# A decoder layer's 16 batches in a software pipeline: new orders and lags for all five queues

## The chip, the cores and the metric

The kernel runs on one core of a Trainium2 chip. The metric is device time in microseconds (us). Names of engines: PE is TensorE, DVE is VectorE, ACT is ScalarE, POOL is GpSimd, SP is SyncE, which here only issues DMAs. PSUM has eight banks of 128 x 512 float32, named bank0 to bank7.

## The reference, cut to what matters

```python
x = x + attn(layernorm(x), wq, bq, wk, bk, wv, bv, wo, bo)           # 16 heads of 16
x = x + xattn(layernorm(x), ctx, ctx, Wq, bq, Wk, bk, Wv, bv, Wo, bo)  # cross attention, see below
x = x + moe(layernorm(x), Wr, br, W1, W2, Ws1, Ws2)                  # 32 experts, 6 a token, + shared
```

x is (16, 128, 256) float32: 16 batches of 128 tokens. Both attentions take a softmax of q k^T * scale and multiply by v, then a projection. The cross attention treats the 128 tokens as the features: x and the context are transposed, so that 256 columns are the rows of its queries and keys, with 16 heads of 8 features. The expert layer routes each token (sigmoid of the logits, four of eight groups by the sum of their two best, six experts among these, weights normalised), and adds relu(x W1^T)^2 W2^T of each expert by its weight, and a shared one that is computed as two more experts.

## The kernel before, in words

Each of the 16 batches b goes through a chain of steps: layer norm 1 (ln1s, ln1a, ln1b), xT (transpose), qk 0 to 3 and v (projections), q_rows and k_rows (DMAs that lay q and k out in high and low parts), p1 0 to 3 (scores for the maximum, four heads each), mT and max (the maximum as rows), p2 0 to 3 (scores again, transposed, for the exponential on ACT), pv 0 to 3 (times v), norm, attnT, wo, layer norm 2, xqk and xv (projections of the cross attention), x_rows, x1c 0 to 15 (cross scores of one head for the maximum), xmT, xmax, x2c 0 to 15 (cross scores again, for the exponential), xpv 0 to 3 (times v, four heads each), xnorm 0 and 1, xattnT, y, layer norm 3, x3T, logits, gates 0 to 15 (sixteen small dependent pieces of the routing on DVE), root 0 to 3 (a power on POOL), gT. After the batches come 34 experts in pairs with all tokens at once, in two halves of 1024 tokens; they have their own loops. Two batches' routing (LATE = 2) is done within the experts.

ORDER gives for each engine one turn: a list of steps, each with a lag. In turn t, step `name n @lag` is done for batch t - lag, if there is one. There are 20 turns. An engine works through its list in this order and waits on semaphores for what a step needs; a turn of one engine needs not lie at the same time as that turn of another. `has` and `turns` unroll the lists. `fill_of`, `KINDS` and `RING` derive the PSUM banks from PE's order: three banks for the scores whose maximum DVE takes (p1, x1c), two for the scores that ACT exponentiates (p2, x2c), one for pv and xpv, one (A) for x3T, xT, v, norm, wo, xnorm 0, gT, xattnT, xv, and one (Bk) for mT, logits, qk, attnT, xnorm 1, xqk, xmT, y. `bank_free` makes PE wait until the fill before in the same bank was read.

A head of the cross attention has 8 features in three parts and some rows for the maximum: 32 rows. Four heads lie under one another in XQK, so head n's matmuls use rows 32 (n mod 4) to 32 (n mod 4) + 31, one quarter of the array's rows (L907, L916):

```python
slot, g, at = bank_of[name, n, b], n // 4, slice(n % 4 * 32, n % 4 * 32 + 32)
for qt in range(NX):
    mm = pe.matmul(score_ring[slot][:, qt * D:(qt + 1) * D], r(XQK[side][at, g, 0, qt * P:(qt + 1) * P]), ...)
```

Lines by step: PE p1 L886, p2 L897, x1c L907, x2c L916, xT L923, qk L930, v L937, mT L942, pv L951, norm L959, attnT L965, wo L971, xqk L977 and L978, xv L983, xmT L990, xpv L1001, xnorm L1009, xattnT L1015, y L1020, x3T L1025, logits L1031, gT L1036; experts L1058 and L1070. DVE: qk L712, p1 L720, x1c L732, mT L741, wo L762, xqk L768, xmT L775, xrsum L781, xnorm L786, y L791. ACT: qk L513, mT L523, p2 L529, x2c L536, pv L541, xpv L545, xqk L551, xmT L556, x3T L572. POOL: layer norms L421 and L423, qk L429, x3T L439 and L441, root L449. In the kernel below, the functions are those that read ORDER and that it drives.

Of the kernel before, what the change touches and what calls it, by code (L numbers as in the profile page):

```python
# [19 lines left out]

ORDER = {
    "PE": """
    x1c 1 @3, x2c 3 @4, x1c 2 @3, x2c 4 @4, v @1, mT @2, x2c 5 @4, x1c 3 @3, x1c 4 @3, x2c 6 @4, x1c 5 @3, x2c 7 @4,
    xpv 0 @4, xpv 1 @4, p2 0 @2, p2 1 @2, qk 0 @1, qk 1 @1, p2 2 @2, p2 3 @2, qk 2 @1, qk 3 @1, pv 0 @2, pv 1 @2,
    pv 2 @2, pv 3 @2, x1c 6 @3, x1c 7 @3, x1c 8 @3, norm @2, x1c 9 @3, x1c 10 @3, x2c 8 @4, x2c 9 @4, attnT @2,
    x2c 10 @4, x1c 11 @3, x2c 11 @4, wo @2, x2c 12 @4, x1c 12 @3, x1c 13 @3, x2c 13 @4, x1c 14 @3, x2c 14 @4,
    x1c 15 @3, x2c 15 @4, xqk @2, gT @6, xpv 2 @4, xpv 3 @4, xv @3, xmT @3, p1 0 @1, xnorm 0 @4, p1 1 @1, xnorm 1 @4,
    x3T @5, p1 2 @1, p1 3 @1, logits @5, xattnT @4, x2c 0 @3, x2c 1 @3, y @4, xT @0, x2c 2 @3, x1c 0 @2
    """,
    "DVE": """  # L30
    mT @2, ln3s @5, x1c 3 @3, gates 7 @6, x1c 4 @3, gates 8 @6, gates 9 @6, gates 10 @6, x1c 5 @3, gates 11 @6,
    gates 12 @6, ln3a @5, ln1s @0, gates 13 @6, gates 14 @6, gates 15 @6, qk @1, ln3b @5, x1c 6 @3, x1c 7 @3,
    rsum @2, norm @2, x1c 8 @3, x1c 9 @3, attnT @2, x1c 10 @3, x1c 11 @3, ln1a @0, wo @2, ln2s @2, ln2a @2,
    x1c 12 @3, ln2b @2, x1c 13 @3, x1c 14 @3, ln1b @0, xqk @2, x1c 15 @3, xmT @3, xrsum 0 @4, xnorm 0 @4, p1 0 @1,
    xrsum 1 @4, xnorm 1 @4, p1 1 @1, logits @5, p1 2 @1, gates 0 @5, gates 1 @5, p1 3 @1, gates 2 @5, gates 3 @5,
    x1c 0 @2, y @4, x1c 1 @2, gates 4 @5, x1c 2 @2, gates 5 @5, gates 6 @5
    """,
    "ACT": """
    qk @1, pv @2, x2c 8 @4, x2c 9 @4, x2c 10 @4, x2c 11 @4, x2c 12 @4, x2c 13 @4, x2c 14 @4, x2c 15 @4, xqk @2,
    gT @6, xpv 3 @4, xv @3, xmT @3, x3T @5, xattnT @4, logits @5, x2c 0 @3, x2c 1 @3, xT @0, x2c 2 @3, x2c 3 @3,  # L40
    x2c 4 @3, mT @1, x2c 5 @3, x2c 6 @3, x2c 7 @3, v @0, p2 0 @1, p2 1 @1, xpv 1 @3, p2 2 @1, p2 3 @1
    """,
    "Pool": """
    root 1 @6, qk @1, root 2 @6, x_bo @2, root 3 @6, ln2a @2, ln1a @0, x3T @5, ln3a @4, root 0 @5
    """,
    "SP": """
    xmax @3, xv @3, x_reset @2, gT @6, max @1, k_rows @0, q_rows @0, x_rows @1
    """,
}

# [1122 lines left out]
```

## Time and profile before

| | us |
|---|---|
| median of 3 runs | 982.18 |
| lowest, highest run | 975.3, 982.5 |
| the profiled execution | 973.75 |
| its span, first to last instruction | 971.4 |
| busy: PE, weight load, DVE, ACT, POOL | 887.3, 700.8, 579.4, 423.2, 350.7 |

The span is that of the profiled execution; its device time is 2.35 us more. Matmuls overlap, and a busy PE isn't a PE at its peak. The granted clock is given as a share of 2.4 GHz: 1.00 or 0.50 at a time, and means between over a stretch.

### The profile page before, as it was taken

Reading aid. Unit: us, or ns where it says so; the run is one execution under the profiler, and the core shown is the slowest. Engines: PE = TensorE matmul, PEld = TensorE weight load, DVE = VectorE, ACT = ScalarE, POOL = GpSimd, SP = SyncE. Lnnn points to the kernel's source line nnn. Section 1 sums busy time; section 2 is a strip of 40 time slices with the busy share of each in tenths; the row PEclk is TensorE's granted clock in tenths of the full one; section 3 lists DMA queues with packets and bytes.
Section 4 is the critical chain, followed back from the end, with each engine's and each line's share of the span. In section 5 each row is a group of like instructions: output and inputs, shape, how many; then the busy total and the mean of one; then the engine's idle time right before and its main releaser. Section 6 shows DMA issues by size and latency. Waiting matters only on the chain.

```text
span 971.4 us, 19152 instructions
## 1 busy us (share of the span) xinstructions
PE 887.3 (91%) x6400; PEld 700.8 (72%) x6400; DVE 579.4 (60%) x1376; ACT 423.2 (44%) x833; POOL 350.7 (36%) x512
## 2 busy tenths in 40 slices
PE   2677999999999999999998989999999999999997
PEld 1555666666666676766665568987989889999996
DVE  4256768777787767777666335545544555454554
ACT  1122545555555555555454524434344343444432
POOL 4010114324443244422433414544544333343341
PEclk8557978987789777887767699999999999999999
DMA  7112221122211221212202024333334454444342
GB/s 211 25 49 73 74 67 42 54 65 74 67 43 44 75 75 45 60 49 75 76 2 80 3 78 131 130 130 130 131 130 130 142 170 152 136 149 138 130 130 97
DMA packets 62226, 88.89 MB, mean 92 GB/s; under 512 B 7297, under 2 KB 42321, under 8 KB 62161
## 3 DMA queue, kind: packets, MB, share of 16 engines
q1 hardware_dynamic: 62128, 88.03, 29.6%
q8 instruction: 38, 0.62, 0.3%
q14 instruction: 28, 0.22, 0.1%
q0 software_dynamic: 32, 0.02, 0.0%
HBM read 59.23 MB, written 2.38 MB: 63 GB/s over the span
## 4 chain that ended last, share of the span: by engine, by line
PE 80%; DVE 7%; ACT 6%; issue 4%; DMA 2%; SPq 1%; POOL 0%; DVEq 0%; ACTq 0%; POOLq 0%
PE bank L1070 20%; PE bank L1058 19%; PE bank L916 8%; PE bank L1001 8%; ACT xprobs L536 4%; PE bank L971 3%; PE bank L886 3%; PE bank L930 3%; PE bank L907 2%; PE bank L897 2%; DVE xnegmax L732 2%; PE bank L937 2%; PE bank L977 2%; PE bank L1009 2%; PE bank L978 1%
## 5 line engine op out<-in xcount | busy, mean ns | idle before, releaser
L1070 PE MATMUL bank<-Q,K 128*128 128x256 f32 x1088 | 201.7, 283 | 4.8 <-DVE XQK L830 4.7
L807 DVE SCALAR_TENSOR_TENSOR xprobs<-bank,probs 128x512 f32<-128x512 f32 x136 | 93.8, 690 | 171.9 <-PE bank L1058 160.7
L1070 PEld LDWEIGHTS bank<-Q,K 128*128 128x128 f32 x1088 | 177.6, 191 | 18.5 <-issue 5.3
L536 ACT ACTIVATE xprobs<-bank 128x512 f32<-128x512 f32 x256 | 143.8, 596 | 80.7 <-PE bank L916 76.3
L732 DVE TENSOR_REDUCE xnegmax<-bank 128x2 f32<-128x512 f32 x256 | 167.8, 681 | 16.7 <-PE bank L907 15.8
L586 ACT ACTIVATE K<-xprobs 128x512 fp32r<-128x512 f32 x136 | 86.1, 633 | 204.5 <-DVE xprobs L807 204.4
L1070 PE MATMUL bank<-Q,XQK 128*128 128x256 f32 x544 | 153.9, 283 | 0.0
L1058 PE MATMUL bank<-x_hi,Q 128*128 128x512 f32 x544 | 149.7, 396 | 3.9 <-DVE logits L796 1.1
L916 PE MATMUL bank<-XQK 32*128 32x256 f32 x512 | 119.1, 382 | 14.6 <-ACT xprobs L536 12.7
L464 POOL CAST Q<-w_sb 128x256 fp32r<-128x256 f32 x136 | 54.6, 402 | 211.8 <-PE bank L1070 206.3
L916 PEld LDWEIGHTS bank<-XQK 32*128 32x128 f32 x512 | 81.2, 233 | 52.5 <-ACT xprobs L536 31.6
L830 DVE TENSOR_TENSOR XQK<-xprobs,K 128x512 fp32r<-128x512 f32 x136 | 109.7, 807 | 10.1 <-ACT xprobs L587 10.1
L1058 PEld LDWEIGHTS bank<-x_hi,Q 128*128 128x128 f32 x544 | 93.5, 190 | 17.9 <-issue 3.5
L449 POOL TENSOR_TENSOR root_gates<-gates,exponents 128x8 f32<-128x8 f32 x64 | 105.3, 1654 | 2.7 <-DVE gates L683 2.6
L466 POOL TENSOR_TENSOR Q<-w_sb,Q 128x256 fp32r<-128x256 f32 x136 | 100.1, 736 | 10.9
L1070 PEld LDWEIGHTS bank<-Q,XQK 128*128 128x128 f32 x544 | 103.8, 191 | 0.0
L907 PE MATMUL bank<-XQK 32*128 32x256 f32 x512 | 94.4, 379 | 4.6 <-DVE xnegmax L732 2.7
L1058 PE MATMUL bank<-x_lo,Q 128*128 128x512 f32 x272 | 84.3, 391 | 0.0
L587 ACT ACTIVATE xprobs<-xprobs 128x512 f32<-128x512 f32 x136 | 83.7, 615 | 0.0
L1001 PE MATMUL bank<-xprobs,XV 128*32 128x256 f32 x1024 | 83.2, 482 | 0.0
L907 PEld LDWEIGHTS bank<-XQK 32*128 32x128 f32 x512 | 62.5, 224 | 16.4 <-DVE xnegmax L732 8.8
L421 POOL TENSOR_SCALAR var_eps<-mean_var 128x1 f32<-128x1 f32 x48 | 10.6, 221 | 176.1 <-DVE mean_var L703 176.0
(127 smaller groups left out, 1116.3 us busy)
## 6 DMA issues: line engine op xcount, KB each, us to landing
probs<-gates_dram SPq DMA_DIRECT2D x68, 512.0 KB, 3.7
w_sb<-experts SPq DMA_DIRECT2D x68, 256.0 KB, 2.7
XQK<-xqk_parts SPq DMA_DIRECT2D x48, 256.0 KB, 2.5
K<-qk_hi SPq DMA_DIRECT2D x32, 128.0 KB, 3.6
Q<-qk_hi SPq DMA_DIRECT2D x64, 64.0 KB, 3.4
ctx<-ctx_in SPq DMA_DIRECT2D x16, 128.0 KB, 2.1
K<-qk_lo SPq DMA_DIRECT2D x16, 128.0 KB, 3.3
Q<-qk_lo SPq DMA_DIRECT2D x32, 64.0 KB, 2.7
```

The costliest lines, as they stand in the source:

```text
L449: nc.gpsimd.tensor_tensor(root_gates[:, at], gates[:, at], exponents[:, at], ALU.pow).then_inc(root_done, 1)
L466: nc.gpsimd.tensor_tensor(w_lo[side][:, at].bitcast(F32R), w_sb[side][:, at], w_hi[side][:, at], ALU.subtract).then_inc(split_done, 1)
L536: nc.scalar.activation(xprobs[:, :, n, :], exp_ring[slot][:].rearrange("p (k t) -> p k t", k=NX), ACT.Exp, scale=XSCALE).then_inc(x2c_done, 1)
L586: nc.scalar.activation(act2_hi[u].bitcast(F32R), act1[u], ACT.Square).then_inc(act2_hi_done, 1)
L732: nc.vector.tensor_reduce(xnegmax[:, :, at], scores, AX.X, ALU.max, negate=True).then_inc(x1c_max, 1)
L807: nc.vector.scalar_tensor_tensor(out=act1[u], in0=bank[4 + u][:], scalar=0.0, in1=groot[side][:, blk, :], op0=ALU.max, op1=ALU.mult).then_ ...
L830: nc.vector.tensor_tensor(act2_lo[u].bitcast(F32R), act2[u], act2_hi[u], ALU.subtract).then_inc(act2_split, 1)
L907: mm = pe.matmul(score_ring[slot][:, qt * D:(qt + 1) * D], r(XQK[side][at, g, 0, qt * P:(qt + 1) * P]), r(XQK[side][at, g, 1, :]), start=T ...
L916: mm = pe.matmul(exp_ring[slot][:, kt * D:(kt + 1) * D], r(XQK[side][at, g, 1, kt * P:(kt + 1) * P]), r(XQK[side][at, g, 0, :]), start=Tru ...
L1001: mm = pe.matmul(pv_bank[32 * j:32 * j + 32, (n % 2) * D:(n % 2 + 1) * D], XV1[side][:, kt, h, :], xprobs[:, kt, h, :], start=(kt == 0), s ...
L1058: mm = pe.matmul(bank[4 + u][:], r(w[side][:, c, :]), r(xs[:, c, at:at + 512]), start=(i == 0), stop=(i == len(parts) - 1))
L1070: mm = pe.matmul(bank[tile // 2][:, (tile % 2) * D:(tile % 2 + 1) * D], r(a[u][:, t * P:(t + 1) * P]), r(w[side][:, 2:4, :]), start=False, ...
```

## The change

ORDER is replaced. The same steps are in it, each once per turn and engine; only their places and lags differ, and with them the assignment of PSUM banks that is derived from PE's list. No instruction of any step is changed, and nothing in the experts' loops.

```diff
 ORDER = {
     "PE": """
-    x1c 1 @3, x2c 3 @4, x1c 2 @3, x2c 4 @4, v @1, mT @2, x2c 5 @4, x1c 3 @3, x1c 4 @3, x2c 6 @4, x1c 5 @3, x2c 7 @4,
-    xpv 0 @4, xpv 1 @4, p2 0 @2, p2 1 @2, qk 0 @1, qk 1 @1, p2 2 @2, p2 3 @2, qk 2 @1, qk 3 @1, pv 0 @2, pv 1 @2,
-    pv 2 @2, pv 3 @2, x1c 6 @3, x1c 7 @3, x1c 8 @3, norm @2, x1c 9 @3, x1c 10 @3, x2c 8 @4, x2c 9 @4, attnT @2,
-    x2c 10 @4, x1c 11 @3, x2c 11 @4, wo @2, x2c 12 @4, x1c 12 @3, x1c 13 @3, x2c 13 @4, x1c 14 @3, x2c 14 @4,
-    x1c 15 @3, x2c 15 @4, xqk @2, gT @6, xpv 2 @4, xpv 3 @4, xv @3, xmT @3, p1 0 @1, xnorm 0 @4, p1 1 @1, xnorm 1 @4,
-    x3T @5, p1 2 @1, p1 3 @1, logits @5, xattnT @4, x2c 0 @3, x2c 1 @3, y @4, xT @0, x2c 2 @3, x1c 0 @2
+    x2c 4 @4, x1c 3 @3, x2c 5 @4, qk 0 @1, x2c 6 @4, x1c 4 @3, x1c 5 @3, x2c 7 @4, xpv 0 @4, x1c 6 @3, x2c 8 @4,
+    x1c 7 @3, x2c 9 @4, xpv 1 @4, p2 0 @2, v @1, p2 1 @2, qk 1 @1, p2 2 @2, qk 2 @1, qk 3 @1, p2 3 @2, pv 0 @2,
+    pv 1 @2, pv 2 @2, pv 3 @2, x2c 10 @4, x1c 8 @3, x2c 11 @4, norm @2, x1c 9 @3, x1c 10 @3, x2c 12 @4, x1c 11 @3,
+    attnT @2, x2c 13 @4, wo @2, x1c 12 @3, x2c 14 @4, x2c 15 @4, x1c 13 @3, xpv 2 @4, x1c 14 @3, x1c 15 @3, gT @6,
+    xqk @2, xv @3, xpv 3 @4, xmT @3, xnorm 0 @4, p1 0 @1, p1 1 @1, xnorm 1 @4, x3T @5, p1 2 @1, logits @5, xattnT @4,
+    p1 3 @1, xT @0, x2c 0 @3, x2c 1 @3, y @4, x2c 2 @3, x1c 0 @2, x1c 1 @2, x1c 2 @2, x2c 3 @3, mT @1
     """,
     "DVE": """
-    mT @2, ln3s @5, x1c 3 @3, gates 7 @6, x1c 4 @3, gates 8 @6, gates 9 @6, gates 10 @6, x1c 5 @3, gates 11 @6,
-    gates 12 @6, ln3a @5, ln1s @0, gates 13 @6, gates 14 @6, gates 15 @6, qk @1, ln3b @5, x1c 6 @3, x1c 7 @3,
-    rsum @2, norm @2, x1c 8 @3, x1c 9 @3, attnT @2, x1c 10 @3, x1c 11 @3, ln1a @0, wo @2, ln2s @2, ln2a @2,
-    x1c 12 @3, ln2b @2, x1c 13 @3, x1c 14 @3, ln1b @0, xqk @2, x1c 15 @3, xmT @3, xrsum 0 @4, xnorm 0 @4, p1 0 @1,
-    xrsum 1 @4, xnorm 1 @4, p1 1 @1, logits @5, p1 2 @1, gates 0 @5, gates 1 @5, p1 3 @1, gates 2 @5, gates 3 @5,
-    x1c 0 @2, y @4, x1c 1 @2, gates 4 @5, x1c 2 @2, gates 5 @5, gates 6 @5
+    gates 7 @6, ln1s @0, gates 8 @6, ln3a @5, gates 9 @6, gates 10 @6, gates 11 @6, gates 12 @6, gates 13 @6,
+    gates 14 @6, gates 15 @6, qk @1, ln1a @0, x1c 6 @3, x1c 7 @3, x1c 8 @3, rsum @2, norm @2, x1c 9 @3, attnT @2,
+    x1c 10 @3, x1c 11 @3, wo @2, ln2s @2, ln2a @2, x1c 12 @3, ln3b @5, ln2b @2, x1c 13 @3, x1c 14 @3, x1c 15 @3,
+    xqk @2, ln1b @0, xrsum 0 @4, xmT @3, xnorm 0 @4, p1 0 @1, xrsum 1 @4, xnorm 1 @4, p1 1 @1, logits @5, p1 2 @1,
+    p1 3 @1, gates 0 @5, gates 1 @5, gates 2 @5, gates 3 @5, y @4, x1c 0 @2, x1c 1 @2, mT @1, gates 4 @5, x1c 2 @2,
+    gates 5 @5, x1c 3 @2, gates 6 @5, x1c 4 @2, ln3s @4, x1c 5 @2
     """,
     "ACT": """
-    qk @1, pv @2, x2c 8 @4, x2c 9 @4, x2c 10 @4, x2c 11 @4, x2c 12 @4, x2c 13 @4, x2c 14 @4, x2c 15 @4, xqk @2,
-    gT @6, xpv 3 @4, xv @3, xmT @3, x3T @5, xattnT @4, logits @5, x2c 0 @3, x2c 1 @3, xT @0, x2c 2 @3, x2c 3 @3,
-    x2c 4 @3, mT @1, x2c 5 @3, x2c 6 @3, x2c 7 @3, v @0, p2 0 @1, p2 1 @1, xpv 1 @3, p2 2 @1, p2 3 @1
+    x3T @5, xattnT @4, xT @0, logits @5, x2c 0 @3, x2c 1 @3, x2c 2 @3, x2c 3 @3, mT @1, x2c 4 @3, x2c 5 @3, x2c 6 @3,
+    x2c 7 @3, x2c 8 @3, x2c 9 @3, xpv 1 @3, p2 0 @1, p2 1 @1, p2 2 @1, v @0, p2 3 @1, qk @0, pv @1, x2c 10 @3,
+    x2c 11 @3, x2c 12 @3, x2c 13 @3, x2c 14 @3, x2c 15 @3, gT @5, xqk @1, xv @2, xpv 3 @3, xmT @2
     """,
     "Pool": """
-    root 1 @6, qk @1, root 2 @6, x_bo @2, root 3 @6, ln2a @2, ln1a @0, x3T @5, ln3a @4, root 0 @5
+    root 3 @6, ln2a @2, x3T @6, ln1a @0, ln3a @4, x_bo @1, root 0 @5, root 1 @5, qk @0, root 2 @5
     """,
     "SP": """
-    xmax @3, xv @3, x_reset @2, gT @6, max @1, k_rows @0, q_rows @0, x_rows @1
+    max @1, q_rows @0, k_rows @0, x_reset @1, xv @2, x_rows @1, xmax @2, gT @5
     """,
 }
```

## Rows read from the trace of the kernel before

**Rows 1.** The page: busy, granted clock in 40 slices, two groups of instructions.
```profile
PE 887.3 (91%) x6400; PEld 700.8 (72%) x6400; DVE 579.4 (60%) x1376; ACT 423.2 (44%) x833; POOL 350.7 (36%) x512
...
PEclk8557978987789777887767699999999999999999
...
L732 DVE TENSOR_REDUCE xnegmax<-bank 128x2 f32<-128x512 f32 x256 | 167.8, 681 | 16.7 <-PE bank L907 15.8
...
L449 POOL TENSOR_TENSOR root_gates<-gates,exponents 128x8 f32<-128x8 f32 x64 | 105.3, 1654 | 2.7 <-DVE gates L683 2.6
```

**Rows 2.** Stages: stretch, length, each engine's busy us, clock, DMA share, GB/s.
```profile
107.00:490.00 383.00, 361.19 (x3061) 257.88 (x3055) 284.92 (x816) 206.61 (x437) 137.93 (x166) 0.84 0.23 61
...
564.00:971.40 407.40, 392.82 (x2482) 351.45 (x2479) 206.85 (x342) 158.30 (x279) 164.91 (x280) 1.00 0.39 132
```

**Rows 3.** DVE in order of time, qk_full alone: start, us, instruction.
```profile
100.59 0.69 DVE L712 TENSOR_TENSOR qk_full<-bank,qkb_sb 128x512 f32<-128x512 f32 x1 [5.71 <-issue]
127.36 0.69 DVE L712 TENSOR_TENSOR qk_full<-bank,qkb_sb 128x512 f32<-128x512 f32 x1 [3.39 <-issue]
...
465.18 0.69 DVE L712 TENSOR_TENSOR qk_full<-bank,qkb_sb 128x512 f32<-128x512 f32 x1 [1.69 <-PE bank L930]
```

**Rows 4.** Stretches as in rows 2 (PE, weight load, DVE, ACT, POOL), within turns.
```profile
99.90:127.30 27.40, 24.65 (x249) 17.72 (x251) 19.70 (x44) 16.63 (x34) 4.38 (x8) 1.00 0.25 67
...
188.70:219.40 30.70, 29.09 (x254) 20.76 (x250) 23.07 (x68) 16.53 (x35) 11.56 (x15) 0.83 0.23 60
...
223.60:233.70 10.10, 9.85 (x51) 6.33 (x53) 6.56 (x16) 4.66 (x10) 4.92 (x7) 0.50 0.38 78
220.20:223.50 3.30, 2.50 (x27) 1.64 (x24) 2.92 (x7) 1.82 (x4) 3.30 (x3) 1.00 0.00 0
```

**Rows 5.** PE in order of time, the turn at clock 1.00.
```profile
105.47 1.13 PE L971 MATMUL bank<-wo_sb,attnT 128*128 128x256 f32 x4
...
109.28 0.70 PE L977 MATMUL bank<-xn,xw_sb 128*128 128x256 f32 x2 [0.17 <-DVE xn L622]
...
110.34 1.93 PE L1001 MATMUL bank<-xprobs,XV 128*32 128x256 f32 x32
...
113.07 0.39 PE L990 MATMUL bank<-eye_sb,xmax_twice 128*32 128x128 f32 x2 [0.16 <-DVE xmax_twice L735]
...
116.49 0.50 PE L916 MATMUL bank<-XQK 32*128 32x256 f32 x4
...
119.55 1.13 PE L937 MATMUL bank<-wqkv_sb,xnT 128*128 128x256 f32 x4
...
126.22 1.05 PE L930 MATMUL bank<-xnT,wqkv_sb 128*128 128x128 f32 x8
```

**Rows 6.** PE in order of time, the low stretch of a later turn.
```profile
224.56 2.08 PE L971 MATMUL bank<-wo_sb,attnT 128*128 128x256 f32 x4
...
229.72 1.22 PE L977 MATMUL bank<-xn,xw_sb 128*128 128x256 f32 x2
...
231.93 2.81 PE L1001 MATMUL bank<-xprobs,XV 128*32 128x256 f32 x32
```

**Rows 7.** PE in order of time, cross scores at clock 1.00.
```profile
210.18 0.28 PE L916 MATMUL bank<-XQK 32*128 32x256 f32 x1
210.19 0.28 PE L907 MATMUL bank<-XQK 32*128 32x256 f32 x2
```

**Rows 8.** All engines in order of time, behind an xqk: ACT, DVE, SP's queue.
```profile
262.56 0.84 ACT L551 ACTIVATE xqk_parts<-bank,xqkb_sb 128x256 fp32r<-128x256 f32 x2 [1.41 <-PE bank L978]
...
263.43 0.88 DVE L768 SCALAR_TENSOR_TENSOR xqk_parts<-bank,xqkb_sb,xqk_parts 128x256 fp32r<-128x256 f32 x2 [1.92 <-ACT xqk_parts L551]
263.47 0.65 SPq L343 DMA_DIRECT2D XQK<-xqk_parts  x1
```

**Rows 9.** PE in order of time at clock 0.50, in the fill: v, qk.
```profile
59.02 2.08 PE L937 MATMUL bank<-wqkv_sb,xnT 128*128 128x256 f32 x4
...
65.43 1.91 PE L930 MATMUL bank<-xnT,wqkv_sb 128*128 128x128 f32 x8
```

## The prediction

> **What bounds the kernel now.** I read the page first. PE is busy 91% of the span, DVE 60%, ACT 44%; in the granted-clock line the first half is ragged and the second half a row of nines [rows 1]. So the second half (the experts) is PE at 2.4 GHz without holes, and this change leaves its code alone. The table by stages then cuts the span [rows 2]: 383 us of full turns at a mean clock of 0.84, 407 us of experts at 1.00. Ahead of the full turns lie 107 us in which the pipeline of batches fills, behind them 74 us in which it drains. The change can act on these three.
>
> Next, one DVE instruction that occurs once a turn (qk_full) is used as a ruler. It starts at 127.36 and at 465.18 us, eleven turns later: 30.71 us a turn [rows 3]. The one before the first of these took 100.59 to 127.36, 26.77 us. The table of stretches says why [rows 4]: in 99.9:127.3 the granted clock was 1.00, in 188.7:219.4 it was 0.83, of which 223.6:233.7 is wholly at 0.50 (1.2 GHz; 1.00 is 2.4 GHz). DVE was busy 19.7 us in the short turn and 23.1 us in the long one (routing isn't running yet in the former), ACT 16.6 and 16.5. What the reader is to see: at full clock a turn is 26.8 us, PE has about 2 us of holes in it, and DVE's 23.1 us would nearly fill it; the low clock adds 3.94 us a turn.
>
> Where the low clock starts is in the same group: in the 3.3 us before it falls PE is busy 2.50 us, with a dependent chain (pv copied by ACT, transposed, divided on DVE, transposed, biased on DVE, then wo) and only cross scores between its links. Its price can be read off one operation at a time, the same steps at 1.00 [rows 5] and at 0.50 [rows 6]: wo 1.13 against 2.08 us (+0.95), from the start of xqk to the start of xpv 1.06 against 2.21 (+1.15), xpv 2 and 3 1.93 against 2.81 (+0.88); the rest of the 3.94, 0.96 us, is cross scores and what waits on them.
>
> **Part 1, cross scores in quarters.** Each step is two matmuls on 32 of the array's 128 rows, n mod 4 names the quarter. Steps of different quarters already run side by side: L916 at 210.18 and L907 at 210.19, 0.28 us each [rows 7]. Old: the eight steps after wo stand as 0,0,1,1,2,2,3,3, four clashes, plus one clash at step 11. New: no group names a quarter twice. A clash costs at most what running side by side saves, some 0.1 us of a step's two matmuls at full clock (an estimate from the 0.28 us of one): 5 x 0.1 = 0.5 us a turn at most. But the eight steps are not what ends that stretch: xqk waits there for the second layer norm (wo, DVE, POOL, DVE), and its row names DVE's xn as what it waited for [rows 5]. I take 0 here, -0.5 to 0 as ends. The groups are also cut differently: between them and full-array steps there are 14 borders a turn now (seven runs of scores) and 20 after (ten). No row prices a border; the most it can cost is that the last score's 0.28 us is no longer overlapped by what follows, some 0.17 us of it, so 0 to +1.0 us a turn for the six more. I take 0.2. The Trainium skill, "TensorEngine Tiling (Array Packing)", Key Properties, says that changing the tiling mode drains the engine; by that rule the turn would get the whole +1.0. Rows 7 neither confirm nor exclude it.
>
> **Part 2, the links of the chain, walked through at full clock.** The old time of each piece is the difference of two starts in [rows 5], the new one its links in the new order.
> - The ruler to wo: was 105.47 - 100.59 = 4.88 us. Now p2 3 stands behind qk, so ACT copies pv somewhat later, but DVE decides: qk 0.69, three x1c at 0.68 [rows 1], then rsum and norm, attnT on PE, attnT on DVE. With about 0.2 a hop 4.7: -0.2.
> - wo to xqk: 109.28 - 105.47 = 3.81. ln3b is put between ln2a and ln2b on DVE, beside x1c 12, while POOL works: +0.1. POOL has roots 0 to 3, 1.65 each [rows 1], and qk_lo ahead of ln2a; they begin about 1 us before the ruler and end 7 after it, just before ln2a is due. If gates ended 1 us later, this would cost up to 1.
> - xqk to xmT: 113.07 - 109.28 = 3.79. xpv 2 has moved ahead, so less lies between; but xmT shares its bank with xqk, and must wait for xqk's own 1.06, ACT 0.84 and DVE 0.88 [rows 8] and hops: 3.1. -0.7. Of the gap, xv and xpv 3 fill half; the rest is a hole.
> - xmT to x2c 0: 116.49 - 113.07 = 3.42. xT now stands ahead, DVE does xrsum 0 ahead of xmax_rows, so xnorm 1 comes later, and logits waits for it: +1.0. The xmax transfer comes behind x_rows' three issues of 0.65 us on SP [rows 8], but has 4.4 us until x2c 0. q_rows and k_rows are nine issues, 5.9 us on SP, from about 4 to 10 us after the ruler, and p1 wants them at 12.5: just covered; if not, up to 0.8. x_reset and the context load now stand ahead of x_rows, 1.1 us of SP, covered by x_rows' own wait for xqk; they wait for x2c 15 and xv, both ahead of it on PE or just behind.
> - x2c 0 to the ruler: 127.36 - 116.49 = 10.87. Four more score steps (18 for 14) are 4 x 0.2 = +0.8 as an estimate, p2 3 leaves it; mT has to wait for y on DVE, which now stands behind p1 3 and four gates, and qk 0 for mT on DVE behind two x1c, about 0.8 each, beside which PE's old waits for ACT between x2c steps go. The net of these is 0 to +1; I take +0.2 with the border's.
> Sum -0.2 + 0.1 - 0.7 + 1.0 + 0.4 = +0.6: 27.4 us at full clock, with 26.6 to 28.4 as ends. DVE with 23.1 us is covered, since its order leaves it idle only before qk. ACT (16.5) is covered. Fill and drain: the lags are nearly all renumbered turn borders (x3T on POOL now stands after root 3 of the same batch; the last one then delays the first expert split by about a root's four steps, while PE still has xpv 3 and xnorm ahead of its first use): 0, with -5 to +5 as ends.
>
> **Part 3, the clock.** What PE did before each fall is the sparse chain from pv to wo. The new order keeps it (with eight score steps in it for ten), so a fall is still possible there, though with less room; v (1.13 us of full-array work) is moved out of the scores between y and xpv 0, which leaves a second sparse stretch of some 4 us with one qk step in it. When it falls at the first place, the price is wo 0.95 + xqk 1.15 + one xpv of two 0.44 + about 0.5 = 3.1 us, less than 3.94 since xpv 2 now runs inside the wait for the layer norm. Between none and one a turn, as the old order has, I take two turns in three, for the shorter chain: 2.1 us. Turn 27.4 + 2.1 = 29.5, against 30.71: -1.2 us. Times 12.5 turns: -15 us. From the profiled execution's 973.75 us (span 971.4 and 2.35 around it) that is 959. The median of the runs, 982.18, lies 8.4 above that execution, the lowest run 1.5 above; I put 962.
>
> **The rivals.**
> - Same turn. The fall comes in every turn as now and costs what the holes don't hide: 27.4 + 3.3 = 30.7. For it: eleven turns of the old order have one and the same length though the work allows another, so the clock and the turn hold each other. Against: the chain is shorter. 973 to 983, say 978. Chance 0.26.
> - Slower, by the second sparse stretch. Place: from y to xpv 0 and 1. Price if the clock falls there: the full-array work behind it at 0.50, v 2.08 for 1.13 and the two pairs of qk 1.91 for 1.05 each [rows 5, 9], +2.7, with xpv 0 and 1 0.88 and p2 about as much less what the waits for DVE hide: +3. With a fall at both places 27.4 + 3.1 + 3 = 33.5; it decides once the mean turn passes 31.5, which is both places in every third turn with one in all the others. Mean 32.5: +22, so 996. For: holes are now spread over the turn, and POOL, ACT and PE wait on DVE's order. Against: dense work is 6 us long behind it. Chance 0.20.
> - Slower, by borders. All six borders at the upper bound and the upper end of the walk: 28.4 + 0.8 + 2.6 = 31.8, 1.1 x 12.5 = +14: 988. The page of the Trainium skill named above would give this one. Chance 0.08.
> - The change doesn't do what it says: scores of different quarters ran side by side before, so that part may give nothing. It is in the sum already at 0.
>
> **How the numbers follow.** Forecast 962 with chance 0.46; its own range is 932 (no low stretch: 12.5 x 3.3 = 41 us less) to 972. About 1%, 10 us, is what a measurement of this kernel can tell from no change. The forecast lies under that bound, the first rival within, the two slower ones beyond: 0.46, 0.26, 0.28. The range takes the forecast's cases but for the last of the low end, the whole of "same", and the slower ones to 1000: 936 to 1000.
>
> **What would show it.** The distance of two qk_full starts: 29 to 30 us on average, 27.4 where the clock is 1.00 throughout. The table by stretches: clock about 0.88 in the full turns for 0.84. wo 4.7 us behind the ruler; xmT about 3.1 us behind xqk with a hole before it that ends on DVE's xqk_parts; qk 0 waiting for max_rows. Clashes: no L907 or L916 of 0.50 us beside one another. It is wrong if the fast turn is over 28.4, if turns are 30.7 again, or if a low stretch lies over v and qk.

## The result, and the profile after

| | before | after |
|---|---|---|
| median | 982.29 us | 946.53 us |
| lowest, highest run | 975.3, 982.5 (4 runs) | 944.64, 948.46 (4 runs) |
| profiled execution, its span | 973.75, 971.4 us | 948.08, 945.8 us |
| mean granted clock of the span | 0.875 | 0.901 |

The ratio as estimated from the fast runs is 0.968, with an interval of 0.964 to 0.972: the new order is 3.2% faster (the quotient of the two medians is 0.964, 35.8 us). 962 had been forecast, with a range of 936 to 1000.

The page of the kernel after, the same lines as in [rows 1]:

```profile
PE 853.9 (90%) x6397; PEld 666.7 (70%) x6400; DVE 580.9 (61%) x1376; ACT 425.6 (45%) x833; POOL 349.9 (37%) x512
...
PEclk8655998989988889888886799999999999999999
...
L732 DVE TENSOR_REDUCE xnegmax<-bank 128x2 f32<-128x512 f32 x256 | 165.5, 679 | 20.3 <-PE bank L907 20.3
...
L449 POOL TENSOR_TENSOR root_gates<-gates,exponents 128x8 f32<-128x8 f32 x64 | 105.1, 1660 | 14.6 <-DVE gates L683 13.2
```

DVE, ACT and POOL do what they did, to 3 us. PE's busy time is 33 us lower for the same matmuls, and the clock line has more nines in its first half. The ruler, in DVE's order of time (start, us, instruction, and in brackets the idle time before it), against [rows 3]:

```profile
98.91 0.69 DVE L712 TENSOR_TENSOR qk_full<-bank,qkb_sb 128x512 f32<-128x512 f32 x1 [5.98 <-issue]
...
243.38 0.69 DVE L712 TENSOR_TENSOR qk_full<-bank,qkb_sb 128x512 f32<-128x512 f32 x1 [2.67 <-PE bank L930]
272.89 0.69 DVE L712 TENSOR_TENSOR qk_full<-bank,qkb_sb 128x512 f32<-128x512 f32 x1 [3.64 <-PE bank L930]
301.90 0.69 DVE L712 TENSOR_TENSOR qk_full<-bank,qkb_sb 128x512 f32<-128x512 f32 x1 [2.33 <-PE bank L930]
...
447.23 0.69 DVE L712 TENSOR_TENSOR qk_full<-bank,qkb_sb 128x512 f32<-128x512 f32 x1 [3.67 <-PE bank L930]
```

From the first to the last of the same thirteen rulers it is 348.32 us, 29.03 a turn; before, it was 465.18 - 100.59 = 364.59, 30.38 a turn. Where the 25.6 us of span went: fill 1.7 (the first ruler), twelve turns 16.3, drain 7.4 (from the last ruler to the first matmul of the experts' part, at 538.27 now and 563.65 before: 91.0 us for 98.5), experts 0.2. The first of the twelve turns has no routing yet and was wholly at 1.00 before; without it the mean is 29.10 us a turn for 30.71.

The table by stretches of the kernel after (length, then PE, weight load, DVE, ACT, POOL busy, clock, DMA share, GB/s):

```profile
98.90:447.20 348.30, 321.14 (x2946) 220.32 (x2944) 273.82 (x780) 199.44 (x416) 130.95 (x158) 0.89 0.23 64
243.40:262.80 19.40, 17.34 (x172) 12.07 (x170) 17.53 (x45) 11.13 (x25) 7.78 (x10) 1.00 0.34 93
262.80:269.70 6.90, 6.47 (x55) 3.23 (x53) 5.54 (x23) 3.04 (x6) 1.86 (x4) 0.51 0.02 5
...
447.20:538.20 91.00, 76.03 (x615) 45.28 (x615) 53.95 (x163) 45.48 (x93) 36.34 (x40) 0.77 0.15 46
```

What the reader is to see: the low stretch of a turn is 6.9 us long here, where [rows 4] had 10.1. Summed from 100 to 450 us, the time at the low level fell from 112.6 to 78.5 us. In the drain the mean clock was 0.69 before and is 0.77.

PE in order of time shows where in the turn the low stretch lies now (the turn of the ruler at 243.38):

```profile
247.76 1.13 PE L971 MATMUL bank<-wo_sb,attnT 128*128 128x256 f32 x4
...
251.58 0.70 PE L977 MATMUL bank<-xn,xw_sb 128*128 128x256 f32 x2 [0.21 <-DVE xn L622]
...
254.65 0.38 PE L990 MATMUL bank<-eye_sb,xmax_twice 128*32 128x128 f32 x2 [0.49 <-DVE xqk_parts L768]
...
259.44 0.51 PE L916 MATMUL bank<-XQK 32*128 32x256 f32 x4
...
261.85 0.27 PE L942 MATMUL bank<-eye_sb,max_twice 128*32 128x128 f32 x1 [0.24 <-DVE xres L791]
...
263.29 1.19 PE L930 MATMUL bank<-xnT,wqkv_sb 128*128 128x128 f32 x4 [0.43 <-DVE max_rows L741]
...
265.15 1.94 PE L1001 MATMUL bank<-xprobs,XV 128*32 128x256 f32 x16
...
267.02 0.58 PE L907 MATMUL bank<-XQK 32*128 32x256 f32 x1
267.02 0.58 PE L916 MATMUL bank<-XQK 32*128 32x256 f32 x1
267.03 0.58 PE L907 MATMUL bank<-XQK 32*128 32x256 f32 x1
267.04 0.58 PE L916 MATMUL bank<-XQK 32*128 32x256 f32 x1
...
269.97 1.02 PE L937 MATMUL bank<-wqkv_sb,xnT 128*128 128x256 f32 x4
```

wo takes 1.13 us, the duration that [rows 5] has at 1.00: the clock no longer falls between pv and wo. In this turn it falls behind y, at mT and qk 0, where PE waits for max_rows, and it is back before v. Of one group's steps four different quarters start within 0.02 us (267.02 to 267.04).

The turns aren't all alike. In the next one the clock falls about 2 us earlier, at 290.1, so that y runs at the low level (1.04 us for 0.70) and xpv 1 no longer does (1.07 us at 297.63, for 1.94 in the turn above):

```profile
289.48 0.50 PE L916 MATMUL bank<-XQK 32*128 32x256 f32 x4 [0.45 <-DMA XQK<-xmax_rows]
289.92 1.04 PE L1020 MATMUL bank<-xattnT,xw_sb 128*128 128x256 f32 x2
```

From 214 us on the two kinds alternate: a fall 17.0 to 17.3 us behind the ruler in turns of 28.4 to 29.0 us, one 19.0 to 19.4 behind it in turns of 29.3 to 29.5. The same 6.8 us of low clock so costs some 0.7 us more at the later place. In the kernel before, the fall came 4.0 to 4.2 us behind every ruler from 127 us on, lasted 10.2 us each time, and all these turns were 30.6 to 30.8 us long.

### The profile page after: what moved, and what is told of

The parts are those of the page before. It is cut to its first block, busy times and chain, and to the rows that moved or that the text cites. A ratio compares the mean times of both kernels' runs of the same rounds, so it can differ in the third digit from the quotient of the medians.

```text
span 945.8 us, 19149 instructions
## 1 busy us (share of the span) xinstructions
PE 853.9 (90%) x6397; PEld 666.7 (70%) x6400; DVE 580.9 (61%) x1376; ACT 425.6 (45%) x833; POOL 349.9 (37%) x512
## 4 chain that ended last, share of the span: by engine, by line
PE 73%; DVE 10%; issue 6%; ACT 5%; DMA 2%; SPq 2%; POOL 2%; DVEq 0%; ACTq 0%; POOLq 0%
PE bank L1070 21%; PE bank L1058 19%; PE bank L1001 6%; PE bank L916 4%; PE bank L930 4%; DVE xnegmax L732 2%; PE bank L897 2%; PE bank L886 2%; PE bank L971 2%; PE bank L907 2%; PE bank L951 2%; DMA XQK<-xmax_rows 1%; PE bank L937 1%; PE bank L1009 1%; PE bank L977 1%
## 5 line engine op out<-in xcount | busy, mean ns | idle before, releaser
L536 ACT ACTIVATE xprobs<-bank 128x512 f32<-128x512 f32 x256 | 141.2, 596 | 87.1 <-PE bank L916 85.6
L732 DVE TENSOR_REDUCE xnegmax<-bank 128x2 f32<-128x512 f32 x256 | 165.5, 679 | 20.3 <-PE bank L907 20.3
L830 DVE TENSOR_TENSOR XQK<-xprobs,K 128x512 fp32r<-128x512 f32 x136 | 109.8, 807 | 10.1 <-ACT xprobs L587 10.1
L916 PE MATMUL bank<-XQK 32*128 32x256 f32 x512 | 103.0, 391 | 9.3 <-DMA XQK<-xmax_rows 5.6
L1001 PE MATMUL bank<-xprobs,XV 128*32 128x256 f32 x1024 | 93.1, 497 | 0.0
L907 PE MATMUL bank<-XQK 32*128 32x256 f32 x512 | 90.7, 386 | 2.0 <-DVE xnegmax L732 2.0
L916 PEld LDWEIGHTS bank<-XQK 32*128 32x128 f32 x512 | 66.4, 230 | 35.4 <-ACT xprobs L536 19.1
L907 PEld LDWEIGHTS bank<-XQK 32*128 32x128 f32 x512 | 58.5, 230 | 31.1 <-DVE xnegmax L732 17.6
```

The costliest lines, as they stand in the source:

```text
L536: nc.scalar.activation(xprobs[:, :, n, :], exp_ring[slot][:].rearrange("p (k t) -> p k t", k=NX), ACT.Exp, scale=XSCALE).then_inc(x2c_done, 1)
L732: nc.vector.tensor_reduce(xnegmax[:, :, at], scores, AX.X, ALU.max, negate=True).then_inc(x1c_max, 1)
L830: nc.vector.tensor_tensor(act2_lo[u].bitcast(F32R), act2[u], act2_hi[u], ALU.subtract).then_inc(act2_split, 1)
L916: mm = pe.matmul(exp_ring[slot][:, kt * D:(kt + 1) * D], r(XQK[side][at, g, 1, kt * P:(kt + 1) * P]), r(XQK[side][at, g, 0, :]), start=Tru ...
L1001: mm = pe.matmul(pv_bank[32 * j:32 * j + 32, (n % 2) * D:(n % 2 + 1) * D], XV1[side][:, kt, h, :], xprobs[:, kt, h, :], start=(kt == 0), s ...
```

## The experiments

The kernels ran in three groups, each on a chip of its own; beside them the kernel before took 977.2, 979.4 and 977.4 us. A run is told by its median and its ratio to the kernel before.

**All heads of a group in one quarter.** Two kernels, the new order and the old one, with steps 4q to 4q + 3 on quarter q; nothing else differs. Nearly every group of steps now names a quarter twice or more: far more clashes than the five that the change took away. (x1c 6 and 7 with x2c 8 and 9 still use two quarters.)

```diff
-slot, g, at = bank_of[name, n, b], n // 4, slice(n % 4 * 32, n % 4 * 32 + 32)
+slot, g, at = bank_of[name, n, b], n % 4, slice(n // 4 * 32, n // 4 * 32 + 32)
...
-at = n % 4 * 4 + n // 4
+at = n // 4 * 4 + n % 4
...
-xorder = (4 * (rows % 4) + rows // 32) * 8
+xorder = (4 * (rows // 32) + rows % 4) * 8
```

> The new orders, but the heads are laid out so that the four heads n = 4k to 4k+3 lie in the same quarter of the array (and the four groups take turns); no queue's order changes. Theory 'quarters': the gain of the new order is that the scores of a group run side by side; without that a turn of 29.0 us goes to 30.7 or more, total 965 to 985 us. Theory 'clock' (my prediction): side by side is worth at most 0.1 us a step and mostly lies beside other waits; 64 matmuls cost up to 16 x 0.2 = 3 us of PE time a turn, a part of it in holes, so +0.5 to +1.5 us a turn, 952 to 966 us.

> The old orders with the same relayout of heads. Theory 'quarters': the old order gets little from the quarters, so it loses little (under 5 us) where the new one loses 20 or more. Theory 'clock': the old order ran its groups side by side as well (all but five clashes), so it loses as much as the new one or more: +5 to +20 us, 987 to 1002 us.

The new order took 1022.81 us (1013.68 to 1032.9), ratio 1.050 (1.041 to 1.058): 76 us more than with quarters, far above both expectations. The old order took 982.03 us (972.54 to 991.75), 5 more than the kernel before and not to be told from no change. The table by stretches of the new order without quarters:

```profile
236.80:256.00 19.20, 18.21 (x168) 13.63 (x166) 17.22 (x45) 10.40 (x23) 7.13 (x9) 1.00 0.34 94
256.00:266.40 10.40, 10.40 (x63) 6.76 (x63) 6.07 (x23) 4.95 (x10) 4.21 (x5) 0.51 0.01 3
333.50:373.40 39.90, 39.01 (x248) 28.14 (x246) 23.59 (x68) 17.00 (x35) 11.87 (x14) 0.66 0.17 46
```

At 1.00 the clashes cost nearly nothing up to x2c 0: from the ruler to it this kernel needs 253.09 - 236.81 = 16.28 us, the new one 259.44 - 243.38 = 16.06. The rest of the turn has no stretch at 1.00 in this trace to compare. The loss shows there: the low stretch behind y is 10.4 us long instead of 6.9, PE is busy in all of it, and a turn with one such stretch is 32.2 us instead of 29.5. At 0.50 the eight matmuls of four score steps take 1.23 us on two quarters (262.24 to 263.47), on four 0.81 (267.02 to 267.83). The longer stretch is the smaller part: in the two turns of this trace that have only 6.8 us of low clock, those of the rulers at 99.70 and 470.27, a turn is 30.5 and 31.1 us. So with the stretch as long as in the new order a turn is still 1.6 to 2.4 us longer (an estimate: one is the last of the twelve, against 29.5, the other the first, against 28.2), and the 3.4 us more of low clock add some 1.2. Three turns hold still more low clock (38.8, 35.2 and 39.9 us long; the last row is one, at a mean of 0.66): from 100 to 450 us there are 136.5 us of it, against 78.5. Of the 65.6 us between the two profiled executions 53 lie in the twelve turns, half of that in these three, and 11 in the drain. Why the low stretches last longer isn't shown.

The old order without quarters had four whole turns at 1.00, each 27.5 us; the table of the first:

```profile
227.70:255.20 27.50, 26.71 (x250) 20.70 (x246) 22.87 (x67) 16.54 (x35) 12.31 (x15) 1.00 0.26 67
```

So the old order, with routing and with every clash, needs 27.5 us a turn at 1.00, and PE is busy 26.7 of it, where the turn of [rows 4] without clashes and routing has 24.65: at full clock the clashes are work for PE, but mostly in its holes. The new order, for which 27.4 was forecast, can't be much better where the clock is full.

**Full-array matmuls filled in ahead of six x1c.** Again for both orders: six matmuls of zeros, 512 columns each, so that the sparse chain is denser (x1c 0 to 5 of the new order, 6 to 11 of the old).

```diff
+if n in (0, 1, 2, 3, 4, 5):
+    pe.matmul(score_ring[slot][:], zeros[:, 0:P], zeros[:], start=True, stop=True)
 for qt in range(NX):
```

> The new orders; ahead of the matmuls of x1c 0 to 5 one more matmul of zeros, 128 x 128 by 512 in bf16, into the bank that x1c is about to overwrite: six a turn of some 0.21 us at full clock, in the sparse stretch between y and xpv. Theory 'clock': the granted clock stays at 1.00 through the turns; the turn is then my walk's 27.4 us and what of the 1.3 us of filling isn't in holes, 27.4 to 28.4, total 920 to 940 us. Rival: what PE does in that stretch isn't what decides on the clock, the low stretch stays, and the turn grows by 0.5 to 1.3 us: 952 to 962 us.

> The old orders with the same filling ahead of x1c 6 to 11, in the sparse stretch between pv and wo (x1c 12 to 15 and x2c have none). Theory 'clock': the old turn at a clock of 1.00 is 26.8 us with 23.1 instead of 19.7 us of DVE work, so 27 to 28 us with the filling: 930 to 950 us, as fast as the new order with its low stretches. Rival 'order': the old orders are slower in themselves and stay over 29.5 us at full clock, 965 us or more.

The new order took 1036.13 us (1027.01 to 1042.46), ratio 1.057 (1.048 to 1.066); the old one 1002.34 (1000.55 to 1006.36), ratio 1.027 (1.020 to 1.034). Both theories of the clock failed: the denser chain didn't hold it (134.2 us of low clock in the new order, in the slowest of its four runs, which is the profiled one), and where there was less of it, in the old order (65.3 against 112.6), the turns were 31.1 to 33.4 us anyway. The filling was no small probe: the one turn of the new order with it that was wholly at 1.00 (from 401.96 us) took 29.62 us, 2.2 more than the 27.4, so that even a clock held at 1.00 would have gained nothing. What it costs stands in PE's order of time, the new order with filling at 1.00:

```profile
484.07 0.39 PE L907 MATMUL bank<-zeros 128*128 128x512 bf16 x1
484.38 0.50 PE L909 MATMUL bank<-XQK 32*128 32x256 f32 x2
484.81 0.39 PE L907 MATMUL bank<-zeros 128*128 128x512 bf16 x1
485.13 0.38 PE L909 MATMUL bank<-XQK 32*128 32x256 f32 x1
```

One filling and the score step alone behind it take 0.74 us (484.07 to 484.81). Without borders a matmul of zeros takes 0.21 us: four of the same form stand in a row ahead of the experts, 1.03 us together and 0.39 the first (the new order again, 533.39; (1.03 - 0.39) / 3). A step behind others of its kind in one quarter takes 0.24 (in the old order without quarters L916 and L907 start at 234.64, 234.88 and 235.12). That leaves 0.29 us for a border in and a border out. The prediction had priced six more borders at 0.2 us of a turn, with 1.0 as the end; by this they are three such pairs, an estimate of 0.9 us, if a border with any other step costs what one with the filling does. The Trainium skill, "TensorEngine Tiling (Array Packing)", Key Properties, has the engine drain when the tiling mode changes, and this trace agrees in kind: a border costs time.

**The new order again, and four variants of it.** A control; v put back among the scores between y and xpv 0; y moved ahead of three gates; and the experts' first loads issued one step later.

> The new orders unchanged, so that the runs beside it can be read against it: 944 to 949 us as before.

```diff
-p2 0 @2, v @1, p2 1 @2
+p2 0 @2, p2 1 @2
...
-x2c 5 @4, qk 0 @1,
+x2c 5 @4, v @1, qk 0 @1,
```

> The new orders, but PE does v directly ahead of qk 0, among the scores between y and xpv 0, instead of between p2 0 and p2 1. No score group is cut further by it. Theory 'clock': the low stretch that begins there in every turn no longer begins; the turn falls from 29.0 us to my walk's 27.4 (27.0 to 27.8), total 922 to 932 us, mean granted clock of the full turns 0.95 or more. Rival 'waits': the turn is set by the links (mT waiting for y, qk 0 for max_rows, xmax landing) and v only shifts PE's work into a stretch where PE is late: clock up by 0.05 at most, 940 to 952 us.

```diff
-gates 0 @5, gates 1 @5, gates 2 @5, gates 3 @5, y @4, x1c 0 @2, x1c 1 @2, mT @1, gates 4 @5
+gates 0 @5, y @4, x1c 0 @2, gates 1 @5, x1c 1 @2, mT @1, gates 2 @5, gates 3 @5, gates 4 @5
```

> The new orders, but DVE does y right after gates 0 and x1c 0, 1 and mT ahead of gates 2 to 4. Theory 'waits': mT's wait for y (0.24 us) and qk 0's wait for max_rows (0.43 us) go, 0.5 to 0.7 us a turn, 938 to 942 us. Theory 'clock': shorter holes in the sparse stretch take little from the low stretch; the turn hangs on where the low stretch lies: 940 to 950 us.

```diff
-if (name, b) == ("x_rows", B - 1):
+if (name, b) == ("xmax", B - 1):
```

> The new orders, but SP issues the two loads of the experts' gates (512 KB each, for the expert stage) after the last xmax instead of ahead of xmax of batch 14. The wait of 3.92 us that the new order's trace shows at 491 us (x2c 0 for xmax_rows' transfer) goes: total 3 to 4 us less, 941 to 945 us. Rival: the transfer is late for another reason (x_rows of batch 15 ahead of it), and nothing changes.

The control took 946.31 us (942.96 to 949.54), ratio 0.968 (0.961 to 0.976): the result stands on another chip.

v back took 945.71 (934.7 to 953.15), 0.969 (0.961 to 0.977): the same median with a wide spread. Its runs order themselves by the clock: 934.7 us at 0.925, 945.65 and 945.76 at 0.911 and 0.909, 953.15 at 0.899. Its profiled execution, the 934.7, gives what the new kernel's trace doesn't have, turns wholly at 1.00:

```profile
235.00:262.40 27.40, 24.82 (x248) 17.47 (x246) 23.21 (x67) 16.60 (x35) 11.80 (x15) 1.00 0.24 67
292.20:319.50 27.30, 24.86 (x248) 17.47 (x246) 23.22 (x68) 16.59 (x35) 11.84 (x15) 1.00 0.24 68
```

The clock still falls in it: five times 17.7 to 19.8 us behind the ruler, for 3.4 or 6.8 us, and five times 4.5 to 4.8 us behind it, at wo, for 3.4 us. Turns of this second kind are 27.5 to 27.8 us long (27.05 the one without routing), so a short fall at the first place costs at most 0.4 us.

y earlier took 947.79 (947.08 to 957.31), 0.972 (0.963 to 0.980): no gain.

The later experts' loads took 942.0 (939.98 to 946.55), 0.964 (0.957 to 0.971), 4.3 us less than the control, with runs of the two that overlap (942.96 to 949.54 there). What the traces show of it is in the drain of the new order. PE in the kernel after, in order of time:

```profile
495.15 0.79 PE L916 MATMUL bank<-XQK 32*128 32x256 f32 x4 [3.92 <-DMA XQK<-xmax_rows]
```

And SP's queue just before it, in the same columns:

```profile
488.73 2.45 SPq L367 DMA_DIRECT2D probs<-gates_dram  x2
491.22 0.66 SPq L334 DMA_DIRECT2D XQK<-xmax_rows  x1
```

The 32 KB of xmax stand behind two 512 KB loads that nobody needs yet, and x2c 0 waits 3.92 us for them. With the loads behind xmax this wait is gone, and from the last ruler to the experts it is 86.1 us against the control's 89.4: 3.3 us, what had been expected.

**v late in the old order**, as the new one has it.

```diff
-x1c 2 @3, x2c 4 @4, v @1, mT @2,
+x1c 2 @3, x2c 4 @4, mT @2,
...
-p2 0 @2, p2 1 @2, qk 0 @1,
+p2 0 @2, v @1, p2 1 @2, qk 0 @1,
```

> The old orders, but PE does v between p2 0 and p2 1, as in the new order, instead of among the scores after x2c 4. Theory 'clock': taking the dense v out of the scores opens a second place at which the clock can fall, so the old turn of 30.7 us gets a second or a moved low stretch: 31 to 33 us, 985 to 1010 us. Rival 'links': PE's work is the same, and the turn stays at 30.7, 975 to 984 us.

It took 984.02 us (982.55 to 984.78), 7 more than the kernel before, at the border between the two expectations. There were 81.9 us of low clock from 100 to 450 instead of 112.6, and the one low stretch of a turn took other forms: of the eleven turns with routing four had two short ones of 3.4 us, behind xqk and behind y, three a short and a long one, and four a single one of 6.8 us behind y. The turns didn't get shorter (30.9 to 31.4 us, three of them some 33), and PE's order of time says why:

```profile
264.73 3.35 PE L1001 MATMUL bank<-xprobs,XV 128*32 128x256 f32 x32
...
278.18 3.45 PE L1001 MATMUL bank<-xprobs,XV 128*32 128x256 f32 x32
```

Each short stretch lies on a pair of xpv, which takes 1.4 and 1.5 us more than the 1.93 of [rows 5]. What low clock costs hangs on the work under it: here 6.8 us of it add 2.9 to the four xpv alone, in the new order 6.5 us add some 1.6 to the turn.

**The variants together.** v back, the later loads and v's matmuls done twice (`for c in (0, 1, 0, 1)`); v back with the later loads; and these two with y earlier. The edits are those above.

> The new orders with v among the scores and the gates' loads after the last xmax, and v's matmuls done twice (the second time with the same result): 0.95 us more full-array work a turn at full clock in the stretch where the clock fell. Theory 'clock': nearly every turn is at 1.00, 27.4 us and what of the 0.95 isn't in the holes, 27.9 to 28.4 us, total 928 to 938 us and a smaller spread than the 18 us of v done once. Rival: the clock still falls now and then and the work is lost: 945 to 955 us.

> The new orders with v among the scores and the gates' loads after the last xmax: the two changes of e6 and e8 together. If they add: 945.7 - 4.3 = 941 us in the median, 931 us at best. If the clock sets the result by chance of where the windows of low clock fall, the spread of runs stays at 15 us or more.

> e11 with DVE's y right after gates 0 (e7's change). Theory 'waits': mT and qk 0 come 0.5 us earlier; with the low stretches gone this now tells in the turn: 0.5 x 13 = 6 us under e11, 932 to 937 us. Rival 'clock': 938 to 945 us, no better than e11.

v twice took 968.51 us (966.05 to 972.72). Two turns wholly at 1.00 took 27.8 and 27.9 us, about as expected, but more full-array work at the second sparse place did not keep the clock up: there were 92.2 us of low clock from 100 to 450, at several places of a turn, one stretch over p1 and the scores to v, where v's eight matmuls then take long:

```profile
280.51 3.73 PE L937 MATMUL bank<-wqkv_sb,xnT 128*128 128x256 f32 x8
```

v back with the later loads took 937.61 us (935.53 to 944.5, six runs), 9 less than the new kernel, with 53.9 us of low clock. With y earlier as well it was 938.48 (935.15 to 941.2), the same. Its ruler has whole turns at 1.00 shorter than any with v back alone, 26.72 us:

```profile
214.69 0.69 DVE L712 TENSOR_TENSOR qk_full<-bank,qkb_sb 128x512 f32<-128x512 f32 x1 [2.07 <-PE bank L930]
241.41 0.69 DVE L712 TENSOR_TENSOR qk_full<-bank,qkb_sb 128x512 f32<-128x512 f32 x1 [1.19 <-PE bank L930]
```

Of its turns wholly at 1.00 three are 26.7 and one 27.15 us long; the six of v back, alone and with the later loads, are 27.1 to 27.6. So y earlier saves some 0.6 us of a full-clock turn, and the other turns give it back.

**What the runs of the kernel before say by themselves.** One of its 11 runs in the last group took 939.13 us, with a mean clock of 0.929; the others took 973.01 to 984.23 at 0.879 to 0.864. (Because of that one run the last three kernels and the old order with v late have no ratio here; their medians are compared.) In the first group one of 13 took 956.05 at 0.909. Low time is twice the missing share of the clock times the span: 133 us in the run of 939.13 (span 936.8), 263 in one of 981.8 at 0.866. That is 45 us of time for 130 us of low clock, 0.35 each; the run of 956.05 (span 953.7) has 174 us, and against the others of its group gives 0.28 to 0.30. The rate holds within one order only: the old order with v late has some 47 us less low time than the kernel before and takes 7 us more. By the same reckoning the kernel before has 243 us in its profiled span, the new one 187, v back 140.

## Why the prediction came out

**The sum as a whole.** The profiled execution was forecast at 959 and took 948.1. Of these 11 us the fill and drain are 9.1 and the turns 1.3; the other 5 of the 15.5 between 962 and 946.5 come from where the median lies beside that execution (put 3 above it, measured 1.6 below). The turns with routing gained 1.6 us each where 1.2 were forecast, and the first one, without, lost 1.4.

**The walk at full clock (27.4 us): right in its sum, partly by luck.** v back, the new order but for one step, has turns of 27.3 and 27.4 at 1.00. The links of the new kernel's turn at 243.38: ruler to wo 4.38 (forecast 4.7), wo to xqk 3.82 (3.9), xqk to xmT 3.07 with 0.49 us of idle before it that ends on DVE's xqk_parts (3.1, with that hole), xmT to x2c 0 4.79 (4.4). Together 16.06 against 16.1. qk 0 waits 0.43 us for max_rows in this turn, as put (at 293.58, in the next, it doesn't wait). But the walk started from the 26.77 us of a turn without routing and had no term for routing. With y early the turn without routing is 26.00 us at 1.00 (from 98.60 us; DVE 19.7 us busy), and with v back, y early and routing it is 26.7. So routing adds some 0.7 us (an estimate, since v lies elsewhere in the second), and the order's own +0.6 must be near nothing. By the same token the old turn at 1.00 is at most 27.5 us and not 26.8, and the low clock cost it 3.2 us or a little more, not 3.94.

**Part 1, quarters at 0: not tested as it stands, and priced at one level of the clock only.** What the five clashes of the old order were worth, no run separates. (That no group of the new order names a quarter twice isn't quite so: x2c 2 and x1c 2, with two steps between them, share one.) With many more clashes the old order loses 5 us or nothing, and up to x2c 0 at full clock the new one 0.2 us, so 0 was sound there, though a step in line behind others of its quarter takes 0.24 us, more than the 0.1 put for a clash. At half the clock PE is busy in nearly the whole of the stretch, what covered the scores is gone, and serial ones are on the path: the new order without quarters takes 76 us more. That quarters matter there stood in no term of the sum.

**Borders at 0.2 us of a turn: too low.** The runs show 0.29 a pair, an estimate of 0.9 a turn by itself. That the whole walk came out at 27.4 all the same means that other terms of the last link, +0.4 in the sum with the border's, are smaller; which, isn't separated.

**xmax lands in time: nearly.** In the twelve turns x2c 0 waits for it four times, 1.8 us in all (0.45 at 289.48), and in the drain 1.00 at 463.70 and 3.92 at 495.15.

**Part 3, the clock: the size nearly right by luck, the place wrong.** The forecast had the fall between pv and wo in two turns of three, at 3.1 us each, 2.1 a turn. The trace has it in every turn, around the second sparse place, for 6.5 us on average (78.5 us in 350, times 29.03), and it costs 29.03 - 27.4 = 1.6. More falls, each at half the price and elsewhere, gave nearly the same product. The rival that went slower had named this place, behind y with v out of the scores, but priced it at 3 and added it to the first. What it missed: in both kinds of turn the low stretch ends before v, so that neither v (1.02 us) nor the later qk run at half; only qk 0, the scores around it, xpv 0 and, by kind, xpv 1 or y do. The sign of being wrong, a low stretch over v and qk, is half met.

**Fill and drain at 0, -5 to +5: beyond that end.** They gave 1.7 and 7.4 us. In the drain the clock goes with it: 0.77 for 0.69, 41 us at the low level for 61, over a stretch in which the other engines are as busy as before. It could have given 3 more without the wait for xmax behind the experts' loads, which the prediction didn't see.

**Where the gain comes from.** Most of it is what the low clock costs; how much exactly, the ways of reckoning don't agree on. By turns: at 1.00 the old order needs at most 27.5 us (with every clash) and the new one, taken from v back, 27.4, so that the low clock costs 3.2 us a turn before and 1.6 now, and that is nearly all of the turns' gain. By runs: 56 us less low time at 0.28 to 0.35 is 16 to 20 of the 25.6 us, with a rate that is known for the old order alone. At equal clock: the old order's run of 956.05 us, at 0.909, is 11 us above the new kernel's two at 0.907 (944.64 and 944.98, in another group). These 11 of the 35.8 us are the order itself and the cheaper place of its low stretches. In its one run of 939.13 us the old order did, without any change, better than the new one does.

That the old order's 10.2 us of low clock a turn became 6.5 is shown; which property of the new order does it is not. With clashes in nearly every group the new order's stretch is 10.4, so quarters are needed for it there. Moving v late alone moves and splits the stretch without a gain. Why the clock falls at one place and not at another is open. Denser work was put there in three ways (filling in both orders, v twice) and none held the clock: in the new order with filling it still fell 17 to 22 us behind the ruler in nearly every turn and stayed low for longer, in the other two it fell in part elsewhere. The filling multiplies zeros; whether other data would have done otherwise wasn't tried.

## What to carry to other kernels

Price a reordering at both levels of the clock: what is hidden behind DVE at 2.4 GHz can be PE's own path at 1.2, and steps that run side by side on parts of the array pay there. Compare runs by their mean granted clock before giving a difference of some per cent to the code; here one and the same kernel took 939 and 984 us. Large loads for the next stage go behind the last small transfer that the present one waits for.

## What the runs showed of the hardware

- A change between a full-array matmul and a 32-row step costs about 0.29 us for the two borders, in and out, at 2.4 GHz (0.74 us for a pair whose parts take 0.21 and 0.24).
- Four 32-row matmuls on four quarters start within 0.02 us of one another and take 0.58 us each at 1.2 GHz; eight take 0.81 us on four quarters and 1.23 us on two.
- The granted clock fell at one place turn after turn, just ahead of wo in the old order (4.0 to 4.2 us behind the ruler, for 10.2 us), and at two alternating places around y and qk 0 in the new one, in turns of which PE was busy for more than nine tenths; adding work for PE didn't stop it.
- 6.8 us of low clock cost a turn some 0.7 us more or less by where they lay, 2 us apart (turns of 28.7 and 29.4 us in the mean).
- 32 KB issued behind 1 MB of loads were there for PE about 3.9 us after SP began to issue them (491.22 to 495.15), without the loads after 2.2 us (484.25 to 486.48, the kernel with the later loads).
